# A GCN layer and a low-rank FFN over 79 node tiles: the first three steps in another order, and left columns of each product first

**Trace summary.** The page is one execution under the profiler, slowest core; times in us unless marked ns, Lnnn a source line. Parts: engine busy times, 40 slices in busy tenths (PEclk is TensorE's granted clock), DMA queues, the critical chain, the costliest instruction groups (busy, mean ns, idle before and its releaser), DMA issues.

```text
span 1256.5 us, 21519 instructions
## 1 busy us (share of the span) xinstructions
PE 1229.1 (98%) x6402; PEld 1035.0 (82%) x6402; DVE 1097.7 (87%) x2950; ACT 684.2 (54%) x900; POOL 757.3 (60%) x581
## 2 busy tenths in 40 slices
PE   6899999999999999999999999999999999999997
PEld 5578888888888888888888888888888888888885
DVE  7788888888888988888888888888988888888876
ACT  6355555555555555555555555555555555555553
POOL 7456666666666656666666666666666666666541
PEclk7889999999999999999999999999999999999999
DMA  7122222222222222222222222222222222222101
GB/s 265 57 69 82 83 83 97 84 87 95 85 94 83 83 81 83 84 87 97 84 89 92 91 88 83 85 81 84 82 91 93 90 95 89 86 91 85 54 34 55
DMA packets 39960, 109.99 MB, mean 88 GB/s; under 512 B 12412, under 2 KB 13500, under 8 KB 39926
## 3 DMA queue, kind: packets, MB, share of 16 engines
q1 hardware_dynamic: 26054, 89.03, 19.3%
q0 software_dynamic: 13872, 20.55, 6.1%
HBM read 89.47 MB, written 41.00 MB: 104 GB/s over the span
## 4 chain that ended last, share of the span: by engine, by line
PE 93%; DVE 4%; issue 1%; ACT 0%; DMA 0%; POOL 0%; SPq 0%; DVEq 0%; ACTq 0%; POOLq 0%
PE ps_z L1475 67%; PE ps_q L1533 6%; PE ps_t L1495 5%; PE ps_t L1484 5%; PE ps_q L1542 3%; PE ps_q L1543 3%; PE ps_a L1430 3%; DVE in_tile L858 1%; DVE ln_st L864 0%; DVE in_tile L878 0%; PE ps_q L1362 0%; PE ps_t L1351 0%; DMA shared<-in_x 0%; DVE ln_a L792 0%; DVE ln_st L949 0%
## 5 line engine op out<-in xcount | busy, mean ns | idle before, releaser
L1475 PE MATMUL ps_z<-w_hi,yt_hi 128*128 128x512 f32 x1264 | 494.5, 391 | 4.9 <-DVE shared L1036 4.9
L1475 PE MATMUL ps_z<-w_hi,yt_lo 128*128 128x512 f32 x1264 | 495.7, 392 | 0.0
L1475 PE MATMUL ps_z<-w_lo,yt_hi 128*128 128x512 f32 x1264 | 495.6, 392 | 0.0
L474 POOL TENSOR_TENSOR gn_r<-shared,in_tile 128x1024 fp32r<-128x1024 f32 x77 | 186.3, 2420 | 408.4 <-issue 305.3
L653 ACT CAST yt_hi<-ps_t 128x1024 fp32r<-128x1024 f32 x77 | 78.0, 1013 | 422.2 <-PE ps_t L1484 422.2
L1475 PEld LDWEIGHTS ps_z<-w_hi,yt_hi 128*128 128x128 f32 x1264 | 238.1, 188 | 58.3 <-DVE shared L1036 5.0
L1475 PEld LDWEIGHTS ps_z<-w_lo,yt_hi 128*128 128x128 f32 x1264 | 238.2, 188 | 49.4
L1475 PEld LDWEIGHTS ps_z<-w_hi,yt_lo 128*128 128x128 f32 x1264 | 238.2, 188 | 47.2
L864 DVE BATCH_NORM_STATS2 ln_st<-shared 128x6 f32<-128x512 f32 x316 | 194.8, 678 | 6.9 <-DMA shared<-in_x 6.9
L489 POOL TENSOR_TENSOR shared<-shared 128x1024 f32<-128x1024 f32 x78 | 187.3, 2401 | 9.3 <-ACT shared L658 9.3
L481 POOL TENSOR_TENSOR xt_r<-shared,xt_r 128x1024 fp32r<-128x1024 f32 x77 | 185.2, 2405 | 0.0
(11 more groups left out here) (236 smaller groups left out, 1620.9 us busy)
## 6 DMA issues: line engine op xcount, KB each, us to landing
shared<-in_x SPq DMA_DIRECT2D x78, 512.0 KB, 3.2
out<-shared SPq DMA_DIRECT2D x78, 512.0 KB, 2.7
shared<-in_L_gnn_W SPq DMA_DIRECT2D x8, 512.0 KB, 6.4
shared<-in_x,idx_src POOLq DMA_INDIRECT x79, 3.5
g_dinv<-dinv_dram,idx_dinv POOLq DMA_INDIRECT x78, 2.7
shared<-in_L_ffn_U SPq DMA_DIRECT2D x1, 1024.0 KB, 6.4
shared<-in_L_ffn_V SPq DMA_DIRECT2D x1, 1024.0 KB, 6.9
shared<-in_L_gnn_b SPq DMA_DIRECT2D x1, 512.0 KB, 4.2
```

What stands on the lines that cost most here:

```text
L474: pool.tensor_tensor(gn_r[:, :], gn_t, gn_hi_t.bitcast(F32), ALU.subtract).then_inc(gn_lo, 1)
L1475: mm = pe.matmul(ps_z[:, h * H2:(h + 1) * H2], y_part, w_part, start=(k == 0 and part == 0), stop=last)
```

**Timings so far.**

- median of 3 runs: 1258.52 us (1258.18 to 1258.53)
- the profiled execution: 1258.33 us, span 1256.5 us
- TensorE (PE) busy: 1229.1 us, 98% of the span
- VectorE (DVE): 1097.7 us, 87%
- GpSimd (POOL): 757.3 us, 60%
- ScalarE (ACT): 684.2 us, 54%
- chain of waits: PE 93%, DVE 4%, issue 1%
- the products (L1475): 3 groups of 1264 matmuls, 391 to 392 ns each, overlapping

**Computes.**

```python
edge_index = stack([src, dst])                 # 12,500 edges, sorted by dst, 10,000 of them self-loops
x = x + gnn(layernorm(x), edge_index, W, b)    # x: 10000 x 1024, W: 1024 x 1024
x = x + ffn(layernorm(x), U1, V1, b1, U2, V2, b2)

def gnn(x, edge_index, W, b):
    # self-loops are added once more
    deg  = segment_sum(1, dst)
    norm = rsqrt(deg)[src] * rsqrt(deg)[dst]
    return relu(segment_sum((x @ W)[src] * norm, dst) + b)

def ffn(x, U1, V1, b1, U2, V2, b2):            # rank 256, hidden 64
    return (gelu((x @ U1) @ V1 + b1) @ U2) @ V2 + b2
```

**Change tried.**

- The order of the 48 matmuls of every product: all 24 of the left 512 columns, then all of the right. Before, the halves took turns every six matmuls.
- The cuts of the products of the first and second tile.
- TensorE: more of `first_layer` goes between the degree counts, `second_layer(1, 0)` goes to step -2, `second_layer(1, 1)` and the rests nearer to the front.
- VectorE: in step 0 both bias additions stand ahead of the coefficients; step 1 has an order of its own, with coefficients ahead of the low part; `remaining_tables` goes to step -2.
- The low part of b2 goes from VectorE to GpSimd, ahead of the gathers; with it the x rows of tile four are loaded before the `dinv` store, and those of tile three right after the second half of the second layer.
- ScalarE: another order in steps -1 and 0 and a Gelu of one column at the start. GpSimd: the first tile's residual one step earlier.

```diff
--- before.py
+++ after.py
@@ -43,8 +43,8 @@
     LINKS = 8
     IDLE = 14
     CUTS = (16, 31, 31, 48, 48)
-    OPENING = (18, 33, 37, 41, 45)
-    EARLY = {1: (15, 31, 31, 48, 48), 2: (10, 27, 30, 44, 48)}
+    OPENING = (10, 31, 36, 40, 44)
+    EARLY = {1: (34, 41, 41, 48, 48), 2: (10, 27, 30, 44, 48)}
     WIN = 4
     FIRST = [min(max((CN * c + CN // 2 + P // 2) // P - WIN // 2, 0), NT - WIN) for c in range(CH)]
     PIECES = 5
@@ -140,6 +140,7 @@
         nb_from = below[:, 0:NT]
         ones = sb("ones", [P, 1], F32)
         zero = sb("zero", [P, 1], F32)
+        scrap = sb("scrap", [P, 1], F32)
         heavy = sb("heavy", [P, 1], F32)
         minus = sb("minus", [P, 1], F32)
         iota_t = sb("iota_t", [P, 2 * HT], F32)
@@ -292,6 +293,9 @@
         def in_halves(m, j):
             return isinstance(m, int) and number(m, j) < 2
 
+        def in_first(m, j):
+            return isinstance(m, int) and number(m, j) == 0
+
         def half(h):
             return slice(h * H2, (h + 1) * H2)
 
@@ -340,14 +344,14 @@
                 sp.dma_start(b1_t[h * FF:(h + 1) * FF, :], b1.rearrange("(f o) -> f o", o=1)).then_inc(b1_in, 16)
             sp.wait_ge(slots_ps, 1)
             load(0, 1)
+            sp.wait_ge(b2_low, 1)
+            load(0, 3)
             sp.wait_ge(dinv_ready, 1)
             sp.dma_start(dinv_dram.rearrange("(p t) o -> p (t o)", p=P), dinv[:, :]).then_inc(dinv_out, 16)
             sp.wait_ge(uv2_ps, 2)
             sp.wait_ge(tables_ready, 2)
             load(0, 2)
             sp.dma_start(b_all, b.rearrange("(o n) -> o n", o=1).broadcast_to([P, D])).then_inc(b_all_in, 16)
-            sp.wait_ge(b2_low, 1)
-            load(0, 3)
 
             def store(m, j):
                 rows = LAST if isinstance(m, int) and number(m, j) == NT - 1 else P
@@ -424,6 +428,10 @@
             pool.wait_ge(order_ready, 1)
             for k in range(6):
                 split_low(k)
+            pool.wait_ge(w_lo_ready, 6)
+            pool.wait_ge(b2_hi, 2)
+            pool.tensor_tensor(uv2_b[96:97, :], b2_t[96:97, :], uv2_b[96:97, :].bitcast(F32), ALU.subtract).then_inc(b2_low, 1)
+            pool.wait_ge(b2_low, 1)
 
             last_row = pool.to_reg(N - 1)
             last_dinv = pool.to_reg(P * NT - 1)
@@ -536,7 +544,7 @@
                         stage(1, 0)
                         return
                     tm, tj = tile(m, j, -1)
-                    if exists(tm, tj) and not ends(tm, tj, 1):
+                    if exists(tm, tj) and not ends(tm, tj, 1) and not in_first(tm, tj):
                         residual(tm, tj)
                     tm, tj = tile(m, j, -2)
                     if exists(tm, tj) and not ends(tm, tj, 2):
@@ -548,6 +556,8 @@
                     if exists(tm, tj):
                         gather_rows(tm, tj)
                         gather_dinv(tm, tj)
+                    if in_first(m, j):
+                        residual(m, j)
                     tm, tj = tile(m, j, 2)
                     if exists(tm, tj):
                         low_rows(tm, tj)
@@ -576,6 +586,7 @@
                 act.copy(w_hi[:, k, :], w_stage[:, k % WB, :]).then_inc(w_hi_ready, 1)
 
             act.wait_ge(zero_ready, 1)
+            act.activation(scrap[:, :], zero[:, :], ACT.Gelu_apprx_tanh)
             act.copy(shared[:, 0:2 * D], zero[:, :].to_broadcast([P, 2 * D])).then_inc(g_zero, 1)
             act.wait_ge(ident_ready, 4)
             act.activation(neg_ident, ident[:, :], ACT.Identity, scale=-1.0).then_inc(neg_ready, 1)
@@ -756,12 +767,14 @@
                     return
                 if isinstance(m, int) and number(m, j) == -1:
                     high_part(0, 0)
+                    second_layer(1)
                     second_layer_low(0)
+                    second_layer_low(1)
+                    high_rows(0, 1)
                     own_rows(0, 1)
-                    high_rows(0, 1)
-                    second_layer(1)
-                    second_layer_low(1)
                     return
+                if in_first(m, j):
+                    order = [(1, high_part), (0, relu), (2, high_rows), (2, own_rows)]
                 for shift, what in order:
                     tm, tj = tile(m, j, shift)
                     if exists(tm, tj) and not (what is relu and ends(tm, tj, 1)):
@@ -1104,12 +1117,6 @@
                 chain(dve.scalar_tensor_tensor(didx_e[e, 0:CL], lo_i[:, 0:CL], float(NT), hi_i[:, 0:CL], ALU.mult, ALU.add))
                 chain(dve.tensor_copy(didx_e[e, CL:CL + 1], didx_e[e, 0:1]))
 
-            def bias_low():
-
-                dve.wait_ge(b2_hi, 2)
-                dve.tensor_tensor(uv2_b[96:97, :], b2_t[96:97, :], uv2_b[96:97, :].bitcast(F32),
-                                  ALU.subtract).then_inc(b2_low, 1)
-
             def source_dinv():
 
                 dve.wait_ge(dinv_ps, 1)
@@ -1212,6 +1219,7 @@
                         row_coefs(0, 0)
                         neighbour_rows(0, 0)
                         first_spread()
+                        remaining_tables()
                         first_low_rows()
                         return
                     if isinstance(m, int) and number(m, j) == -1:
@@ -1228,21 +1236,29 @@
                         neighbour_rows(0, 1)
                         return
                     if isinstance(m, int) and number(m, j) == 0:
-                        remaining_tables()
-                        dve.wait_ge(x_in[2], 16)
-                        for h in range(2):
-                            measure(1, x_t, 2, h)
+                        statistics(0, 2)
                         if over:
                             general(0, 1)
                         mix(0, 1, over)
                         add_bias(0, 0, 0)
                         low_part(0, 1)
-                        neighbour_statistics(0, 2)
+                        add_bias(0, 0, 1)
                         coefs(m, j)
                         row_coefs(0, 2)
                         neighbour_rows(0, 2)
-                        add_bias(0, 0, 1)
-                        bias_low()
+                        return
+                    if isinstance(m, int) and number(m, j) == 1:
+                        second_statistics(0, 0)
+                        statistics(0, 3)
+                        if over:
+                            general(0, 2)
+                        mix(0, 2, over)
+                        coefs(m, j)
+                        low_part(0, 2)
+                        add_bias(0, 1, 0)
+                        row_coefs(0, 3)
+                        neighbour_rows(0, 3)
+                        add_bias(0, 1, 1)
                         return
                     final, other = divmod(NT - 1, B), divmod(NT - 2, B)
                     if isinstance(m, int) and number(m, j) == NT:
@@ -1376,13 +1392,16 @@
                     mm = pe.matmul(deg_z[:, 2 * t:2 * t + 2], row_hot[:, t, :], halves[:, :], start=True, stop=True)
                 return mm
 
-            first_layer(range(KC // 4))
+            first_layer(range(2))
             pe.wait_ge(lo_ready, 1)
             pe.transpose(lo_z, lo_hot, ident[:, :]).then_inc(lo_ps, 1)
             pe.wait_ge(consts, 15)
             degrees(range(1))
-            first_layer(range(KC // 4, KC // 2))
-            degrees(range(1, DPIECES)).then_inc(deg_ps, 1)
+            first_layer(range(2, 4))
+            degrees(range(1, 2))
+            first_layer(range(4, 5))
+            degrees(range(2, DPIECES)).then_inc(deg_ps, 1)
+            first_layer(range(5, 6))
             pe.wait_ge(over_ready, 1)
             over = pe.value_load(over_i[0:1, 0:1], min_val=0, max_val=1)
 
@@ -1391,13 +1410,14 @@
                 pe.wait_ge(lo_sb, 1)
                 pe.wait_ge(dinv_ready, 1)
                 pe.matmul(dinv_z, lo_turned, dinv[:, :], start=True, stop=True).then_inc(dinv_ps, 1)
-                first_layer(range(KC // 2, KC)).then_inc(uv1_ps, 1)
+                first_layer(range(6, KC)).then_inc(uv1_ps, 1)
                 pe.wait_ge(u2T_sb, 2)
                 pe.wait_ge(v2_in, 16)
                 pe.wait_ge(neg_ready, 1)
                 for r in range(RC):
                     second_layer(0, r)
                 first_layer_rest()
+                second_layer(1, 0)
 
             def neighbours_half(m, j, h):
                 t = number(m, j)
@@ -1457,8 +1477,7 @@
 
 
                 t = number(m, j)
-                order = [(k + i, h) for k in range(0, KC, 2) for h in range(2) for i in range(2)]
-                products = [(k, h, part) for k, h in order for part in range(3)]
+                products = [(k, h, part) for h in range(2) for k in range(KC) for part in range(3)]
                 for k, h, part in products[start:stop]:
                     if in_halves(m, j):
                         if k % (KC // 2) == h == part == 0:
@@ -1567,16 +1586,15 @@
                             general(0, 0)
                         for h in range(2):
```

(7 more changed lines are left out.)

**Estimate beforehand.** TensorE, busy 98% of the span, was taken to bound the kernel. Gains of 8.9 us less 1.2 and 1.6 gave 6.1, rounded up to 6.5: 1252.0 us, range 1249.5 to 1255.5.

**After the run.** Change in run time: -0.25%.

| | before | after |
|---|---|---|
| median | 1258.16 us (1257.80 to 1258.53, 12 runs) | 1255.01 us (1254.51 to 1256.08, 12 runs) |
| span of the profiled execution | 1256.5 us | 1253.0 us |
| PE busy | 1229.1 us | 1226.3 us |
| first product starts | 43.62 us | 44.04 us |
| second product starts | 58.37 us | 57.12 us |

The ratio is 0.9975, 95% interval 0.9967 to 0.9983: 3.15 us or 0.25% faster. Of the 3.5 us by which the spans differ, 2.7 are won by the fourth tile's sum; the rest, 0.9 us, comes in the steady steps, about 13 ns in each (1098.90 us for 73 steps instead of 1099.84). Tiles are counted from one here.

What follows compares the result with a forecast made beforehand.

Steps and rivals of the forecast that it cites:

- The wait for the bias goes: Second tile's product: 4.61 us wait for the first tile's right-half bias goes, through left columns first and addition before coefficients.
- The half clock before: After the bias wait, until 70.64 us: work takes 6.1 us instead of about 3.5; 2.6 us go without long gaps.
- The opening: First steps: 0.68 us wait for low neighbour rows goes; two second-layer passes, 1.0 us, move into TensorE's waiting time.
- No cost at the head: Before the first product: the forecast's sum has no loss there.
- No wait at tile three's sum, and full clock from there: Tile three's neighbour sum: no wait counted; 2.6 us of slow clock won if no long gap stays.
- The forecast's own way to the other side: Near 70 us: new waits bring back half clock, 2.6 us each, and grow about 1 us; 1258 us, same 0.09.
- The give-back behind it: After the second product: transposes wait 1.2 us; tile four's sum waits about 2 us instead of 0.37, net 1.6 more.
- The early table load: ScalarE: loading the table early frees 1.28 us off the path.
- Steady steps unchanged: Steady steps: no change, as the matmuls are the same and already nearly without waits.
- small overlaps: Whole forecast: the summed gain of 6.1 us is rounded up to 6.5 for these.

**Why the prediction was right in direction and too large in size.**

The forecast was 1252.0 us, 6.5 us faster, with a range of 1249.5 to 1255.5; measured were 1255.01 us, 3.15 us faster. The direction held, and the size was double of what came. That the time lies inside the range is in part luck: 0.9 us of it were won in the steady steps, to which the forecast gave nothing, and without them the time would be some 1255.9 us, above the upper bound.

- **The wait for the bias goes.** Right: the second tile's product had waited 4.61 us for the bias addition of the first tile's right half, and does not wait for it now. But the reason was given as two together, the columns and the place of the additions on VectorE. With the old column order put back alone the kernel took 1254.68 us, as fast as with it; with the new columns and the second product's new cuts put alone into the kernel before it took 1258.16 us, no gain. What is left is VectorE's order: the addition of the right half's bias began at 63.79 us before, behind the coefficients and neighbour rows, and at 57.62 us after, so that the half is ready 1.2 us into the second product. No run has that order alone.
- **The half clock before.** Read nearly right: the forecast had 13 products and two neighbour sums in 6.1 us at half clock, the trace has 12 products and the two sums between 64.53 and 70.64 us; the 2.6 us that it put on the slow clock move by 0.1 or so.
- **The opening.** Right in sum: from the first product's start to the second's took 13.08 us instead of 14.75, by 1.67 us, where 0.68 + 1.0 were forecast. Term by term: the wait for the low neighbour rows did not go, it fell from 0.68 to 0.28 us; the three passes of the second layer that stood after 18 products (1.09 us) moved ahead; the last 0.2 us are in smaller gaps.
- **No cost at the head.** Wrong by 0.4 us: the first product starts at 44.04 us instead of 43.62. The low part of b2 on GpSimd held up a VectorE operation of 0.28 us, which took 0.76 us. With that part cut to one column the operation took 0.28 us again and the product started at 43.47 us.
- **No wait at tile three's sum, and full clock from there.** This is the step that failed. The forecast took back the 2.6 us of the slow clock on the condition that no long gap stays, put no wait at the sum of tile three, and had no term for the residual on GpSimd that the change moves forward. The change puts GpSimd's residual of the first tile (2.39 us) at 59.48 us, into the middle of the coefficients of tile three; a VectorE operation of one column, begun at 59.53, was held until that ended at 61.87. The neighbour rows of tile three came at 63.02 us instead of some 60.9, TensorE waited 2.45 us, and then ran at half clock until 72 us: from the sum's start to the product behind the next eight transposes it took 4.56 us, and 2.97 us at full clock in the kernel with a later sum of tile four, which is the same up to there. Wait and clock are 4.0 us, the largest single loss. With only the residual made to wait for those rows, the two one-column operations took 0.35 us together and the rows came at 60.90 us, which shows the cause of the stall. The forecast's own way to the other side, new waits near 70 us that bring the half clock back, is what came once; it priced the clock at 2.6 us each time, and it cost 1.6.
- **The give-back behind it.** Right in size (the coefficients that now stand ahead of tile three's low part are tile four's, and not tile three's as the forecast has it): the waits were forecast at 1.2 us for the transposes and 2 us for the sum of tile four and measured 0.85 and 1.99 us. The x rows were there and VectorE did not wait for them; but coefficients, low part, neighbour rows, high part and GpSimd's low part form one string, and TensorE waited for it at 67, 74 and 80 us. With the sum of tile four placed nine products later, the 1.99 us were gone and 1.35 us stood at 88.62 us.
- **The early table load.** Right: the kernel before loads a table of 1.28 us a second time at 91.45 us, the changed kernel does not; TensorE waits for it in neither.
- **Steady steps unchanged.** Wrong by 13 ns in each, 0.9 us over 73: 1098.90 us instead of 1099.84. With the old order of the columns put back it was 1098.87 us, with the new order put into the kernel before 1099.88. So it is not the columns; the cause is open.

By the common points of the two traces: of 6.1 us summed, 0.4 were lost at the head and 4.0 at tile three, and 0.35 came back at the transposes. Another 0.5 us, which the forecast had not counted, went between the transposes of tile one's second normalisation and the product behind them: 1.32 us before, with a bias wait of 0.25 us, and 0.82 us after. That makes 2.5 us, and 2.7 were there at the fourth tile's sum. With the 0.9 us of the steady steps it is 3.6 us, beside 3.5 us between the spans. The forecast's 0.4 us for small overlaps, on top of the 6.1, had no row behind it.

The main cause of the gain, by elimination, is the new order of VectorE's work and of the loads: the bias of the first tile is added before the coefficients of tile three, which takes the wait of 4.61 us away, and the x rows of tiles three and four are there when VectorE wants them (before, it waited 3.44 us for each of the two). Shown is that the new columns and the second product's cuts win nothing alone (1258.16 us) and that the columns can be taken back at no cost (1254.68 us); which share the additions, the loads and the order of step 1 have was not taken apart. The small size has two causes: the residual on GpSimd that runs in those coefficients, and TensorE's coming too early to the sum of tile four. With the residual moved alone the kernel took 1253.97 us, 1.0 us less than the changed kernel, with intervals that overlap; with the sum of tile four placed after 19 products instead of 10 alone it took 1253.85 us; with both, 1252.36 us. The half clock costs 1.6 us where it falls, by two pairs of stretches with the same instructions; of the one at 68 us, 1.2 us were left at the next transposes (7.26 us after the sum's start instead of 6.07), since at full clock TensorE waited longer there. How often it falls, and so its share of the median, is not settled: with the residual moved it came back at 80 us in the slowest of five executions, the only one with a trace, and with both repairs it stayed away in the fastest of four. The figure with both is 5.7 us below the 1258.09 us that the kernel before took beside it, 0.4 us short of the 6.1 that were summed.

That VectorE and GpSimd can exclude each other is a rule of the Trainium skill, "SBUF — State Buffer", section "SBUF: two separate sides": the pair of ports that the two share is "an **exclusive lock**, not a bandwidth split", and a GpSimd operation, or a VectorE operation in a 2-port mode or with two SBUF inputs (this one only against a GpSimd operation that reads SBUF), has it for its whole length if it starts first. The traces agree with it: the operation held for 2.36 us has two SBUF inputs of one column each, while the statistics of 512 columns from one input took 0.68 us each beside GpSimd's low part that began at 65.04 us. The one of 0.76 us is a TENSOR_SCALAR from SBUF to SBUF, which by the same rule is held only if it runs in a 2-port mode; no view shows the mode. The sign stood in the trace of the kernel before too, in its timeline at 85 us, where an operation of 0.17 us took 0.65 and ended with GpSimd's:

```profile
85.05 2.41 POOL L481 TENSOR_TENSOR xt_r<-shared,xt_r 128x1024 fp32r<-128x1024 f32 x1
...
86.84 0.65 DVE L971 TENSOR_SCALAR ln_v<-ln_mv 128x3 f32<-128x3 f32 x1
```

**What to carry to other kernels.**

When a wait is to be removed, ask what TensorE meets next: alone, the new column order took 4.1 us off one wait, TensorE then waited 6.2 us in three other places, and the kernel took the same time. When work moves on GpSimd, lay its new interval over VectorE's small SBUF operations, for a one-column operation in a chain can cost the whole of a 2.4 us GpSimd operation. And where several waits are left in a short stretch, count on the half clock coming back at one of them, in some executions.

**What the runs showed of the hardware.**

- GpSimd's subtraction of 1024 columns took 2.36 us on one partition and 2.35 to 2.42 us on 128; on one column of one partition 0.19 us.
- One VectorE operation of one column (0.21 us alone) took 2.36 us beside a GpSimd operation of 2.39 us and ended with it: the hold shows as the length of the held operation and not as idle time before it. It went the other way as well: in the kernel before, GpSimd's low part of 65.09 us took 2.88 us instead of 2.40, beside a VectorE subtraction with two SBUF inputs that ran from 64.51 to 65.73 us.
- After one and the same wait of 2.45 us, TensorE fell to the half clock (1.2 GHz, granted clock 0.82 and 0.84 in the two stretches that hold the fall and the rise) in the changed kernel and stayed at 2.4 GHz (1.00) in the kernel that differs only behind it. The 12 times of the changed kernel lie in two groups, 1254.51 to 1255.26 and 1255.92 to 1256.08 us. The three of the upper group have a mean granted clock of 0.985, the nine others of 0.987 to 0.997, and with the old column order it is the same (four executions from 1255.91 us on at 0.985, six below 1254.72 us at 0.987 to 0.996). That the clock makes the groups is likely but was not shown, as no execution of the upper groups has a trace.
- The half clock also came behind a wait of 1.93 us that followed waits of 1.56, 0.23 and 1.12 us, and stayed away in the trace of the kernel where the 1.93 us were taken out; behind the changed kernel's wait of 1.99 us at 80.08 us the clock stayed full (1.00).
